# Weight rounding spread over two stages, and TensorE's side jobs in attention issued in halves

## The edit

GpSimd's rounding is cut into 48 pieces of 512 columns instead of 32 rounds of 768. Pieces 0 to 21 run in the projections, ahead of the copy of the first q; the other 26 run in attention, two for each row tile as long as they last. The input has two buffers, so the next piece is loaded while one is rounded. TensorE's side jobs in attention are cut into halves: one is issued after the next tile's first bank of scores, the other after its third. The small diagonal matrix for v's scale now uses the memory of a buffer that is free by then, and a padding of qint with its own block at the start is gone.

```diff
+PIECE = 512
+WG_PIECES = 2 * D * F // P // PIECE
+WL_PIECES = F * D // P // PIECE
+EARLY = 22
...
+def weight_rounder(nc, pool, buffers, sems, views, first, last):
+
+    w_in, w_sig, w_neg, w_out = buffers
+    s_win, s_wabs, s_wsig, s_wsum, s_wr, s_wout = sems
+    wg_flat, wgd_flat, wl_flat, wld_flat = views
+
+    def load(n):
+
+        wait(pool, s_wr, n - first - 1)
+        src = wg_flat[n, :, :] if n < WG_PIECES else wl_flat[n - WG_PIECES, :, :]
+        pool.dma_start(w_in[:, n % 2, :], src).then_inc(s_win[n % 2], 16)
+
+    def piece(n):
+
+        k = n - first
+        if k == 0:
+            load(n)
+        if n + 1 < last:
+            load(n + 1)
+        pool.wait_ge(s_win[n % 2], 16 * ((n // 2) - (first + (n - first) % 2) // 2 + 1))
+        nc.gpsimd.tensor_scalar(w_sig[:, :], w_in[:, n % 2, :], E4M3_SHIFT, 0.0, ALU.mult, ALU.max).then_inc(s_wabs, 1)
+        nc.gpsimd.tensor_scalar(w_neg[:, :], w_in[:, n % 2, :], -E4M3_SHIFT, 0.0, ALU.mult, ALU.max).then_inc(s_wabs, 1)
+        pool.wait_ge(s_wabs, k * 3 + 2)
+        nc.gpsimd.tensor_tensor(w_sig[:, :], w_sig[:, :], w_neg[:, :], ALU.add).then_inc(s_wabs, 1)
+        pool.wait_ge(s_wabs, k * 3 + 3)
+        nc.gpsimd.tensor_scalar(w_sig[:, :], w_sig[:, :], E4M3_LEAST, None, ALU.max).then_inc(s_wsig, 1)
+        pool.wait_ge(s_wsig, k + 1)
+        nc.gpsimd.tensor_tensor(w_neg[:, :], w_in[:, n % 2, :], w_sig[:, :], ALU.add).then_inc(s_wsum, 1)
+        pool.wait_ge(s_wsum, k + 1)
+        wait(pool, s_wout, k * 16)
+        nc.gpsimd.tensor_tensor(w_out[:, :], w_neg[:, :], w_sig[:, :], ALU.subtract).then_inc(s_wr, 1)
+        pool.wait_ge(s_wr, k + 1)
+        dst = wgd_flat[n, :, :] if n < WG_PIECES else wld_flat[n - WG_PIECES, :, :]
+        pool.dma_start(dst, w_out[:, :]).then_inc(s_wout, 16)
+
+    return piece
...
-        vdiag = sb("vdiag", [P, DC, P], FP32)
+        vdiag = ctxT[:, 0, :, :]
...
+                round_piece = weight_rounder(nc, pool, (w_in, w_sig, w_neg, w_out),
+                                             (s_win, s_wabs, s_wsig, s_wsum, s_wr, s_wout), weights, 0, EARLY)
+                for n in range(EARLY):
+                    round_piece(n)
+
                 pool.wait_ge(s_qint, 1)
                 nc.gpsimd.tensor_copy(qrep[:, :, :, :], qint[:, 0:D].rearrange("p (h d) -> p h d", h=H).unsqueeze(2).broadcast_to(
                     [P, H, PARTS, HD])).then_inc(s_qrep0, 1)
                 pool.wait_ge(s_qrep0, 1)
+                pool.wait_ge(s_wout, 16 * EARLY)
...
-                def load_weights(n):
-
-                    wait(pool, s_wr, n)
-                    pool.dma_start(w_in[:, 0:WG], wg_flat[n, :, :]).then_inc(s_win, 16)
-                    pool.dma_start(w_in[:, WG:WC], wl_flat[n, :, :]).then_inc(s_win, 16)
-
-                def round_weights(n):
-
-                    pool.wait_ge(s_win, n * 32 + 32)
-                    nc.gpsimd.tensor_scalar(w_sig[:, :], w_in[:, :], E4M3_SHIFT, 0.0, ALU.mult, ALU.max).then_inc(s_wabs, 1)
-                    nc.gpsimd.tensor_scalar(w_neg[:, :], w_in[:, :], -E4M3_SHIFT, 0.0, ALU.mult, ALU.max).then_inc(s_wabs, 1)
-                    pool.wait_ge(s_wabs, n * 3 + 2)
-                    nc.gpsimd.tensor_tensor(w_sig[:, :], w_sig[:, :], w_neg[:, :], ALU.add).then_inc(s_wabs, 1)
-                    pool.wait_ge(s_wabs, n * 3 + 3)
-                    nc.gpsimd.tensor_scalar(w_sig[:, :], w_sig[:, :], E4M3_LEAST, None, ALU.max).then_inc(s_wsig, 1)
-                    pool.wait_ge(s_wsig, n + 1)
-                    nc.gpsimd.tensor_tensor(w_in[:, :], w_in[:, :], w_sig[:, :], ALU.add).then_inc(s_wsum, 1)
-                    pool.wait_ge(s_wsum, n + 1)
-                    wait(pool, s_wout, n * 32)
-                    nc.gpsimd.tensor_tensor(w_out[:, :], w_in[:, :], w_sig[:, :], ALU.subtract).then_inc(s_wr, 1)
-                    pool.wait_ge(s_wr, n + 1)
-                    pool.dma_start(wgd_flat[n, :, :], w_out[:, 0:WG]).then_inc(s_wout, 16)
-                    pool.dma_start(wld_flat[n, :, :], w_out[:, WG:WC]).then_inc(s_wout, 16)
-
+                round_piece = weight_rounder(nc, pool, (w_in, w_sig, w_neg, w_out),
+                                             (s_win, s_wabs, s_wsig, s_wsum, s_wr, s_wout), weights, EARLY, WG_PIECES + WL_PIECES)
                 pool.wait_ge(s_bp, 16)
+                late = list(range(EARLY, WG_PIECES + WL_PIECES))
                 for t in range(NT):
-                    load_weights(2 * t)
                     if t + 1 < NT:
                         pool.wait_ge(s_qT, 2 * t + 2)
                         q_repeat(t + 1)
                     if t > 0:
                         spread(t - 1)
-                    round_weights(2 * t)
-                    load_weights(2 * t + 1)
+                    for n in late[2 * t:2 * t + 1]:
+                        round_piece(n)
                     if t > 0:
                         store(t - 1)
-                    round_weights(2 * t + 1)
+                    for n in late[2 * t + 1:2 * t + 2]:
+                        round_piece(n)
                 spread(NT - 1)
                 store(NT - 1)
                 pool.wait_ge(s_x1out, 16 * NT)
-                pool.wait_ge(s_wout, 32 * WN)
+                pool.wait_ge(s_wout, 16 * len(late))
...
-                def recip_rows(t):
-
-                    pe.wait_ge(s_rsum, t + 1)
-                    for g in range(NG):
+                def recip_rows(t, gs):
+
+                    if 0 in gs:
+                        pe.wait_ge(s_rsum, t + 1)
+                    for g in gs:
                         last = nc.tensor.matmul(pm[:, g * P:(g + 1) * P],
                                                 rsum[:, g * GROUP:(g + 1) * GROUP, :].rearrange("p h d -> p (h d)"),
                                                 ident[:, :], start=True, stop=True)
-                    last.then_inc(s_R, 1)
...
-                def q_transposes(t, b):
-
-                    wait(pe, s_qrep, t)
-                    for h in range(HB):
+                def q_transposes(t, b, hs):
+
+                    if 0 in hs:
+                        wait(pe, s_qrep, t)
+                    for h in hs:
                         last = nc.tensor.transpose(pq[0:PARTS * HD, h, :],
                                                    qrep[:, b * HB + h, :, :].rearrange("t a d -> t (a d)"), identb[:, :])
-                    last.then_inc(s_qT, 1)
...
-                def jobs(t, h):
-
-                    if t > 0 and h == 0:
-                        pv_part(NG * t - 2, 2)
-                        pv_part(NG * t - 2, 3)
-                    if h == 1 and t < NT:
+                def jobs(t, h, s):
+
+                    at = 2 * h + s
+                    if t > 0 and at in (0, 1, 2):
+                        pv_part(NG * t - 2, at + 1)
+                    if t < NT and at == 3:
                         wait(pe, s_attn, NG * t - 1)
-                        q_transposes(t, 1)
-                    if t > 0 and h in (3, 4):
-                        if h == 3 and t < NT:
+                        q_transposes(t, 1, range(0, HB // 2))
+                    if t < NT and at == 4:
+                        q_transposes(t, 1, range(HB // 2, HB))
+                    if t > 0 and at in (7, 8, 9, 10):
+                        if at == 7 and t < NT:
                             pe.wait_ge(s_q3T, 2 * t + 2)
-                        if h == 3 and t == NT:
+                        if at == 7 and t == NT:
                             pe.wait_ge(s_attn, NG * t - 1)
-                        pv_part(NG * t - 1, 2 * h - 6)
-                        pv_part(NG * t - 1, 2 * h - 5)
-                    if t > 0 and h == 5:
+                        pv_part(NG * t - 1, at - 7)
+                    if t > 0 and at == 11:
                         pe.wait_ge(s_attn, NG * t)
-                        recip_rows(t - 1)
-                    if t < NT and h in (7, 8):
-                        if h == 7 and t == 0:
+                        recip_rows(t - 1, (0, 1))
+                    if t > 0 and at == 12:
+                        recip_rows(t - 1, (2, 3))
+                    if t < NT and at in (15, 16, 17, 18):
+                        if at == 15 and t == 0:
                             pe.wait_ge(s_q3T, 2)
-                        if h == 7 and t > 0:
+                        if at == 15 and t > 0:
                             pe.wait_ge(s_attnT, t)
-                        pv_part(NG * t, 2 * h - 14)
-                        pv_part(NG * t, 2 * h - 13)
-                    if h == 9 and t + 1 < NT:
+                        pv_part(NG * t, at - 15)
+                    if t + 1 < NT and at == 19:
                         pe.wait_ge(s_attn, NG * t + 1)
-                        q_transposes(t + 1, 0)
-                    if t > 0 and h in (10, 11):
-                        if h == 10 and t + 1 < NT:
+                        q_transposes(t + 1, 0, range(0, HB // 2))
```

(90 more changed lines are left out.)

## The program it belongs to

```python
q = (layernorm(x) @ Wq + bq);  k, v = ctx @ Wkv + bkv      # 16 heads of 32
q, k = fq_sym(q / sqrt(32), axis=-1), fq_sym(k, axis=-1)   # 127 levels per row
v = fq_sym(v, axis=keys)
attn = fq_unsigned(softmax(q @ k.T), axis=-1)              # 255 levels per row
x = x + (attn @ v) @ Wp + bp
y = layernorm(x).astype(E4M3)
hid = gelu(y @ w_gating[0].astype(E4M3)) * (y @ w_gating[1].astype(E4M3))
out = x + hid.astype(E4M3) @ w_linear.astype(E4M3)
```

## Where the time went without the edit

| what | value |
|---|---|
| median of 3 runs | 1358.84 us (1356.31 to 1360.31) |
| the profiled execution | 1363.51 us, its span 1361.7 us |
| busy over the span | TensorE 79%, VectorE 81%, ScalarE 64%, GpSimd 41% |
| 34 to 240 us (projections): VectorE, TensorE busy | 177.2 and 177.2 of 206 us |
| 100 to 170 us: TensorE busy, granted clock | 68.6 of 70 us, 1.00 |
| 400 to 1000 us (attention): VectorE, TensorE, ScalarE busy | 524.1, 465.8 and 448.7 of 600 us |
| the same: granted clock, DMA share | 0.58 to 0.62, 0.97 to 1.00 |
| GpSimd's L540 and L544 (128x768) | 2772 and 2133 ns each |

### One profiled run, no edit

The page is one execution under the profiler, slowest core; times in us unless marked ns, Lnnn a source line. Parts: engine busy times, 40 slices in busy tenths (PEclk is TensorE's granted clock), DMA queues, the critical chain, the costliest instruction groups (busy, mean ns, idle before and its releaser), DMA issues. The chain is left out here.

```text
span 1361.7 us, 20359 instructions
## 1 busy us (share of the span) xinstructions
PE 1076.6 (79%) x6971; PEld 442.3 (32%) x6988; DVE 1100.4 (81%) x2017; ACT 877.1 (64%) x1493; POOL 552.6 (41%) x393
## 2 busy tenths in 40 slices
PE   4999992777787778877877768788777875499997
PEld 2444441123332233332322323233233332244443
DVE  2888887888988988889898898888988883567766
ACT  0222220787777777777777767677777773588886
POOL 0000000554845649456484582746558455000000
PEclk9999996557566565655656656565675655699999
DMA  4433321899998999999999999999999995800001
GB/s 162 93 93 91 87 54 36 183 186 191 181 190 166 181 174 184 188 180 181 178 174 187 185 173 169 166 183 187 172 193 178 176 194 101 315 1 32 32 1 62
DMA packets 593423, 199.43 MB, mean 146 GB/s; under 512 B 569264, under 2 KB 575408, under 8 KB 593328
## 3 DMA queue, kind: packets, MB, share of 16 engines
q1 hardware_dynamic: 584432, 172.27, 68.2%
q0 software_dynamic: 7936, 23.08, 6.1%
q10 hardware_dynamic: 960, 2.88, 0.6%
HBM read 40.89 MB, written 14.68 MB: 41 GB/s over the span
## 5 line engine op out<-in xcount | busy, mean ns | idle before, releaser
L785 ACT ACTIVATE prob<-scores,bias,stats 128x1024 uint16<-128x1024 f32 (+2 forms) x512 | 611.8, 1199 | 221.7 <-DVE bias L735 219.7
L622 PE MATMUL scores<-k3T,q3T 96*128 96x512 bf16 x1024 | 469.0, 570 | 197.6 <-ACT prob L785 191.7
L724 DVE TENSOR_REDUCE least<-scores 128x1 f32<-128x1024 f32 (+1 forms) x256 | 291.4, 1138 | 6.8 <-PE scores L622 3.9
L731 DVE TENSOR_REDUCE least<-scores 128x1 f32<-128x512 f32 x256 | 176.4, 689 | 91.6 <-PE scores L622 89.4
L622 PEld LDWEIGHTS scores<-k3T,q3T 96*128 96x128 bf16 x1024 | 83.1, 113 | 478.9 <-ACT prob L785 433.1
L721 DVE TENSOR_REDUCE least<-scores 128x1 f32<-128x512 f32 (+1 forms) x256 | 193.9, 757 | 9.6 <-PE scores L622 8.4
L582 PE MATMUL misc<-probT,vint 128*32 128x128 f16 x4096 | 131.9, 309 | 7.0 <-DMA probT<-prob 6.2
L582 PEld LDWEIGHTS misc<-probT,vint 128*32 128x32 f16 x4096 | 98.4, 138 | 108.1 <-issue 97.6
L539 POOL TENSOR_SCALAR w_sig<-w_in 128x768 f32<-128x768 f32 x32 | 88.9, 2778 | 106.1 <-DMA x_scratch<-x 60.8
L735 DVE CUSTOM_DVE_ANT_0 moved<-least,stats 128x3 f32<-128x3 f32 x256 | 114.5, 447 | 9.0
L785 ACT ACTIVATION_READ_ACCUMULATOR prob<-scores,bias,stats 128x1 f32 x512 | 99.5, 194 | 0.0
(11 more groups left out here) (110 smaller groups left out, 1335.2 us busy)
## 6 DMA issues: line engine op xcount, KB each, us to landing
w_in<-in_L_ffn_w_gating_dram POOLq DMA_DIRECT2D x32, 256.0 KB, 5.7
ctx_in<-in_ctx_dram SPq DMA_DIRECT2D x16, 256.0 KB, 2.7
x_in<-in_x_dram SPq DMA_DIRECT2D x16, 256.0 KB, 2.9
xres<-in_x_dram SPq DMA_DIRECT2D x16, 256.0 KB, 3.6
w_in<-in_L_ffn_w_linear_dram POOLq DMA_DIRECT2D x32, 128.0 KB, 5.8
probT<-prob SPq DMA_TRANSPOSE x256, 4.6
wg_scratch<-w_out POOLq DMA_DIRECT2D x32, 128.0 KB, 2.3
x_scratch<-x POOLq DMA_DIRECT2D x16, 256.0 KB, 4.4
```

The costliest lines, as they stand in the source:

```text
L622: nc.tensor.matmul(banks(T, u, 1), q3T[0:PARTS * HD, h, :], k3T[0:PARTS * HD, h, u * BANK:(u + 1) * BANK], start=True, stop=True).then_inc ...
L724: nc.vector.tensor_reduce(least[:, T % 2, 1:2], banks(T, n, 3 - n), axis=AX_X, op=ALU.max, negate=True).then_inc(s_least, 1)
L731: nc.vector.tensor_reduce(least[:, T % 2, 2:3], banks(T, 3, 1), axis=AX_X, op=ALU.max, negate=True).then_inc(s_least, 1)
L785: nc.scalar.activation(prob[:, T % PBUF, u * BANK:(u + n) * BANK], banks(T, u, n), ACT.Exp, bias=bias[:, T % PBUF:T % PBUF + 1], scale=sta ...
```

## Expected

Attention was taken to be bound by a VectorE loop of reducing the fourth bank, bias, ScalarE's exponential and TensorE's refill, VectorE 88% busy. Sum: 1358.8 - 37 - 20 + 27 = 1329 us, range 1298 to 1362.

## Timing with the edit

Change in run time: +2.0%.

The changed kernel takes 1388.5 us (median of 4, 1384.7 to 1390.2) against 1357.8 for the kernel before on the same chip: 1.0202 times as long, 95% interval 1.0173 to 1.0232. The profiled executions have spans of 1385.6 and 1361.7 us, 23.9 us apart; they divide as follows.

The account below looks back on a forecast made before the run.

Parts of the forecast that it names:

- The halves, 20 us saved: Attention: TensorE's side jobs cut in two cut VectorE's 89 us wait for scores, mostly behind side jobs, by 20 us.
- that gap: Attention: TensorE waits for the second exponential anyway; halves fill this time, but a projection half is itself longer.
- The bias instruction, 37 us: Attention: VectorE's bias, held under two-input GpSimd operations, loses less with fewer, shorter ones; saves about 37 us.
- all 58 us: Attention: lost by 256 biases with mean 447 ns against 0.22 us alone, blamed on two-input GpSimd operations.
- count times length squared: Attention: measure of bias loss; 78 two-input operations of about 1.2 us instead of 96 of 1.8 bring it to 0.36.
- The projections, 27 us: Projections: 22 added rounding pieces on GpSimd move the start of attention later by about 27 us.
- 245 and 15, less 235.9: Projections: 22 pieces end at 245 us, perhaps 15 more for collisions; attention began at 235.9 before.
- 15 us for collisions: Projections: VectorE's some five operations per tile with two SBUF inputs collide with GpSimd's, both directions; perhaps 15 us more.
- The way to the other side that I had named: Projections: 66 two-input GpSimd operations delay VectorE 1.2 us each, about 80 us against 57 saved, about 1382 us; slower: 0.16.
- The chances: Whole kernel: 0.77 faster, 0.07 within 0.3%, 0.16 slower.

## Afterwards

### Why the prediction was wrong

I had forecast 1329 us, faster by 29, from three terms: 37 us saved on the bias instruction in attention, 20 us saved by issuing TensorE's side jobs in halves, and 27 us lost in the projections. Measured: 1388.5 us, slower by 31. The main cause is the halves. With them alone in the kernel before it takes 1386.0 us instead of 1361.7, and with the weight rounding moved but the jobs whole, in their one slot after the third bank, it takes 1357.3.

- **The halves, 20 us saved: the step that failed.** I said that "halves fill the gap in which TensorE waits for the second exponential anyway". That gap stands before banks two and three of the next tile, and these are what VectorE reduces next. A job there delays them whenever it lasts longer than the gap, or the gap isn't there because TensorE is late already. In the changed kernel's timeline two banks and a half product take TensorE 1.51 us, and 3.0 us make a whole tile, while VectorE's own instructions for a tile add up to 2.8 us. The granted clock was 0.50 in this stretch, and 0.60 from 400 to 1000 us. L652 writes scores, and between its rows stand 16 matmuls of a half product each time:

```profile
680.20 1.03 PE L652 MATMUL scores<-k3T,q3T 96*128 96x512 bf16 x2
...
681.72 1.03 PE L652 MATMUL scores<-k3T,q3T 96*128 96x512 bf16 x2
...
683.23 1.03 PE L652 MATMUL scores<-k3T,q3T 96*128 96x512 bf16 x2
```

I had weighed the job against the gap and not asked who waits behind it. With whole jobs in that very place the kernel took 1440.8 us against 1357.3 with them after the third bank, and VectorE's waits in its first two reductions rose from 12.7 to 188.5 us. In the changed kernel, which has halves there, they were 69.2 us without the one before the first bank, against 9.0 in the kernel before; the wait for the fourth bank fell by 37 in return, which is the gain that I had seen, and it is the smaller of the two.
- **A second cost of the halves, not in the prediction at all.** Whole jobs ended in the tile at whose end ScalarE copies their result; the last half ends one slot later, and ScalarE's program was left as it was. It stood 49 us before the copies of the product and 16 before those of q, and its next exponential behind it. How much of the 31 us this is stays open: with the sequence moved half a slot earlier these waits fell to 0.4 us, but TensorE then waited for the copies in the first slot, and the kernel took 1407.6 us. With both slots after the third bank and the sequence unmoved, ScalarE waited 140 us, and the kernel took 1506.6. Cutting the jobs may cost by itself too: TensorE's busy time on them was 267 us with whole jobs and the rounding moved, and 313 in the changed kernel. No run separates that.
- **The bias instruction, 37 us: the size came out, and partly by luck.** The instruction is held up while GpSimd runs a two-input operation, and took 114.5 us in all before. With the rounding as changed and whole jobs it took 77.1, a saving of 37.4, and attention, from its first to its last bank of scores, fell from 895.2 to 852.4 us. The page SBUF — State Buffer of the Trainium skill (section Who interferes with whom) says that VectorE's and GpSimd's shared ports are an exclusive lock, and that VectorE with two SBUF inputs contends for it with a GpSimd instruction that reads SBUF. This case's trace agrees for the two-input operations: a hold of 0.95 us that ended with them, and so did each of the 34 biases that started more than 0.25 us before the end of one. It does not for GpSimd's scalings, which held a bias for part of their length at most. But I had put all 58 us above the free 0.22 us a bias down to the two-input operations of the rounding, and these were 26.6 of them. Another 22.6 were lost by 15 biases that started under GpSimd's copies of q and of the softmax's reciprocals or the addition behind them, which the change leaves as they are, and 8.5 under the rounding's scalings. With whole jobs and the rounding changed the three were 15.2, 3.1 and 2.0 us. So the shorter and fewer two-input operations saved 11.4 us, where count times length squared makes 17 of 26.6, and 19.5 us came from the copies. The longest of these holds, in the kernel before, from a copy of q at 863.05 to the end of the addition:

```profile
863.19 3.14 DVE L735 CUSTOM_DVE_ANT_0 moved<-least,stats 128x3 f32<-128x3 f32 x1
...
865.04 1.26 POOL L523 TENSOR_TENSOR xres<-xres,bp 128x512 f32<-128x512 f32 x1
```

Why the biases are mostly let go after one copy in the other kernel is not shown. The shares also move by where GpSimd happens to stand: with the halves alone, and the rounding as before, the two-input operations held the biases for 40.3 us instead of 26.6, and the copies for 10.4 instead of 22.6.
- **The projections, 27 us: the mechanism right, the size too small.** The terms that I named make 24 us (245 and 15, less 235.9), not 27. Attention starts 38.3 us later in the changed kernel, and its first bank comes 34.7 us later with the same pieces and whole jobs. A piece took 11.7 us where I had counted 10.6. VectorE is 29.8 us late at its last multiplication, where I had allowed 15 us for collisions; GpSimd, which ended its copy of q at 270.1 us, and the drain of 3.7 us at the end of its program for the stage add the rest. With the two-input operations of these pieces taken out VectorE was late by 5.9 us. The 15 us fit the instructions that I had counted: VectorE's with two SBUF inputs took 13.5 us longer. What I had left out are those with one input, some 30 us in all: a rounding went from 427 to 803 ns, and a copy of 16 numbers from 109 to 648. The way to the other side that I had named, 66 operations holding VectorE for their full 1.2 us each, 80 us in all, didn't come, and TensorE's granted clock was 0.95 to 0.97 there.
- **The chances.** The sum without the halves, 1358.8 - 37 + 27 = 1349 us, promised 10 us; that part brought 4.4, as attention and the projections both moved by more than I had said. The strongest way to the other side should have been the order of TensorE's program, the one part of the change that touches the loop that bounds attention.

Behind it stands that the move of the rounding hardly pays: with all pieces left in attention and whole jobs the kernel took 1338.4 us, against 1357.8 for the kernel before on the same chip. The 22 moved pieces cost 35.5 us ahead of the first bank of scores and bring 12 us between the first and the last, and 5 behind it. The gain was in the new form of the rounding. It need not be the shorter pieces: of the 29 us that the biases took less there, 20 were lost under the copies before, and the rounding's two-input operations still cost 23.2 us instead of 26.6.

### What to carry to other kernels

A gap on an engine is not free room: look at what stands behind it in that engine's program, and which engine needs that next. When a side job is cut or moved by one slot, move the instructions of the other engines that take its result over too, or they stand waiting in the middle of their own loop. Where two engines hold each other up, moving the work to another stage may only move the holds: here 35.5 us lost in one stage bought 17 in the others. And when holds are counted, look up what each held instruction started under: most of the saving can come from operations that the change doesn't touch.

### What the runs showed of the hardware

A small instruction of VectorE can be held as a large one is, and ends with the one that holds it. In the projections of the changed kernel the copy of 16 numbers started 0.63 us into a two-input operation of GpSimd, and ended at 131.52, where that ended at 131.50 (timeline):

```profile
129.81 1.69 POOL L101 TENSOR_TENSOR w_sig<-w_sig,w_neg 128x512 f32<-128x512 f32 x1
...
130.44 1.08 DVE L401 COPY stats<-qscale 128x16 f32 x1
...
131.44 0.68 DVE L403 TENSOR_TENSOR qf<-qf,qrecip 128x512 f32<-128x512 f32 x1
```

The two-input instruction L403 behind it ran its normal 0.68 us, so here the price fell on the one that came first and not on the next. It works both ways: at 261.01 us of the changed kernel a two-input operation of GpSimd took 5.31 us instead of 1.26 beside VectorE's scaling of 4.69 us that had started at 260.51, while beside VectorE's still longer multiplication of 8.68 us with one input in PSUM, from 251.80 on, a two-input operation ran its usual 1.27 us.

GpSimd's drain at the end of a stage, an instruction that computes nothing, took longer when more pieces had run in the stage. At the end of the projections it took 0.04 us in the kernel before and 3.66 with 22 pieces there. At the end of attention it took 5.61 us with 26 pieces of 512 columns, 9.21 with 48, and 3.25 with the 32 rounds of 768 columns of the kernel before, so the count of the pieces isn't all that sets it.

Not every operation of GpSimd held VectorE for its length. In the kernel before, the 28 biases that started under L546 (two inputs, 1.80 us) took 0.81 us on the mean, and the 30 that started under L540 (a scaling with two constants, 2.77 us) 0.26, with 0.22 for a free one. The 15 that started under L544 (a maximum with one constant, 2.13 us) took 0.56 on the mean and 0.84 at most.
